# Attention and routed experts on one core: lookup and first gathers of the early tiles, and the last row maxima of a batch, moved in the engines' orders

## The chip, the cores and the metric

The kernel runs on one core of a Trainium2 chip. The metric is the device time of one execution in microseconds (us). The engines are TensorE (PE), VectorE (DVE), ScalarE (ACT), GpSimd (POOL) and SyncE (SP, which issues transfers). Each has its own list of instructions, works through it in order, and waits for the others at semaphores.

## The reference

The input x holds 8 batches of 256 rows of 256 numbers. Two blocks are computed, each added back to x.

```python
# block 1: 16 heads of 64, a context of 120 rows for each batch
q = layernorm(x) @ w_q;  k, v = context @ w_kv
x = x + tanh(g_xattn) * (softmax(q k^T / 8) v @ w_out + b_out)
# block 2: 8 experts, each row goes to its best two
logits = layernorm(x) @ Wr;  two largest of softmax(logits), weights scaled to sum 1
x = x + tanh(g_ffn) * sum over the two: weight * (W2[e] @ silu(W1[e] @ layernorm(x)))
```

## The kernel before

Attention goes batch by batch (batches 0 to 7). Matrix products are made of fp16 parts, a high and a low one of each operand, so most products are three matmuls per piece, and ACT and DVE split each result again (`q_high` and `q_low`, `k_high` and `k_low`, and so on). After the attention of a batch its rows are normed, `logits` (PE) and `choose` (DVE) pick two experts for each row, and `route` and `scatter` write the row numbers into a table by expert. The expert work is cut into 39 tiles of 128 rows of one expert each. The first 13, the early tiles, take rows of batches 0 to 4 only, so that they can start beside the attention of the last batches. Tiles 0 to 9 are interleaved with the attention by hand; the rest run in a loop that PE fills.

How a tile finds its rows: `count_tiles` (DVE, three stages) counts the rows of each expert; its last stage, `place_tiles`, eight small operations (lines 1425 to 1433), gives the block of the table for each tile. `find_rows` (POOL, line 686) gathers these blocks into `found`. `find_T` (PE, lines 1909 and 1910) transposes them into a PSUM bank, `row_ids` (DVE, lines 1485 and 1486) copies row numbers and gates out of it, and `tile_experts` (DVE, line 1443 on) writes each tile's expert, which SP reads to load its weights. Then `tile_gather` (POOL, line 700) fetches a tile's rows and `tile_T` (PE, line 1919) transposes them.

The order of every engine is written out by hand, as a loop over a counter p whose body is a list of calls such as `row_max(p + 1, 3)`; a call outside its batches does nothing. So one place in the list holds for every batch: with PE at p, `values(p, 3, 1)` is the last unit of attention of batch p, `row_scores(p + 1, 3)` the last scores of batch p + 1, from which their row maxima come, `logits(p - 1)` the choice of batch p - 1, and `q_product(p + 2, ...)`, `k_product(p + 2, ...)` and `v_product(p + 1, 1)` already make q, k and v of coming batches.

The row maxima are `row_max(b, 3)` on DVE: a reduction of 128 x 960 scores in PSUM (line 1367), and two small operations that split the result in two bf16 parts (lines 1377 and 1378). `max_T(b, 1)` on PE (line 1770) transposes them for `col_scores`.

The results of PE's small products (q, k, v, logits, `find_T` and others, called jobs) share three PSUM banks in rotation. A job may begin when the job three places ahead of it in PRODUCT_ORDER has left its bank, which DVE tells by `job_free`, counted in the order of FREE_ORDER. So `v_product` ("Vb" of batch p + 1) waits until `q_low` has emptied "Q1" of batch p + 2; in batch 0 q and v come without low parts of the weights, and `v_product(1, 1)` also waits for `weight_low(0, 3, 1)` on DVE (line 1190), the low part of the v weights:

```python
def bank_free(name, b):
    if (name, b) in JOBS.before:
        pe.wait_ge(job_free, JOBS.freed(*JOBS.before[name, b]))
    return j_bank[JOBS.bank(name, b)]
```

`values` (PE, the product of probabilities and v, into o_bank) waits until DVE's `norm_o` (lines 1387 and 1390) has emptied it for the unit before. `p_low` (POOL, line 608) and `split_low` (POOL, lines 653 to 657) make low parts of the probabilities and of the expert weights.

Of the kernel before, what the change touches and what calls it, by code (L numbers as in the profile page):

```python
# [67 lines left out]

PRODUCT_ORDER = (("Awq", 4), ("Q3", 2), ("X2T", -1), ("Q1", 2), ("LG", -1), ("Ka", 2), ("Vb", 1), ("OT0a", 0), ("MT1", 1),
                 ("OT1b", 0), ("FE", -2), ("Kb", 2), ("A3", 2), ("OT0b", 0), ("Q2", 2), ("RK", -1), ("PJ1", 0),
                 ("FL", -30), ("XT", 3), ("PJ0", 0), ("Actx", 3), ("MT0", 2), ("Awk", 3), ("AM", 2), ("OT1a", 1),
                 ("Va", 2), ("Q0", 3),)
FULL_ORDER = (("Awq", 4), ("Q3", 2), ("X2T", -1), ("Q1", 2), ("LG", -1), ("Ka", 2), ("Vb", 1), ("OT0a", 0), ("MT1", 1),
              ("OT1b", 0), ("FE", -2), ("Kb", 2), ("A3", 2), ("OT0b", 0), ("Q2", 2), ("RK", -1), ("FL", -30),
              ("PJ1", 0), ("XT", 3), ("PJ0", 0), ("Actx", 3), ("MT0", 2), ("Awk", 3), ("AM", 2), ("OT1a", 1), ("Va", 2),
              ("Q0", 3),)
HIGH_ORDER = (("Q3", 1), ("Q1", 1), ("Ka", 1), ("Vb", 0), ("OT0a", -1), ("OT1b", -1), ("OT0b", -1), ("Kb", 1),
              ("Q2", 1), ("XT", 2), ("OT1a", 0), ("Va", 1), ("Q0", 2),)  # L80
FREE_ORDER = (("OT0b", -1), ("RK", -2), ("Q2", 1), ("PJ1", -1), ("XT", 2), ("PJ0", -1), ("Awk", 2), ("MT0", 1),
              ("AM", 1), ("OT1a", 0), ("Awq", 3), ("Va", 1), ("Q0", 2), ("Q3", 2), ("X2T", -1), ("Actx", 3), ("Q1", 2),
              ("LG", -1), ("Ka", 2), ("FL", -22), ("Vb", 1), ("OT0a", 0), ("OT1b", 0), ("FE", -2), ("A3", 2),
              ("MT1", 1), ("Kb", 2),)

JOB_BANKS = 3
# [87 lines left out]
def build(nc, x, ctxT, wq, wkv, wo, bo, gx, gf, w1, w2, wr, out, xn2_dram, table, w1_dram):  # L174
    ctx = ExitStack()
    with ctx:
# [356 lines left out]
        def _(pool):  # L533
# [69 lines left out]
            def p_low(b, u, h):  # L603
                if not 0 <= b < B:
                    return
                g = UNITS * b + u
                pool.wait_ge(exp_done[h], g + 1)
                pool.tensor_tensor(pT[g % 2][:, 1, h, :], pT32[:, h, :], pT[g % 2][:, 0, h, :],  # L608
                                   ALU.subtract).then_inc(pT_low[h], 1)
# [112 lines left out]
            for p in range(-8, B + 3):  # L722
                p_low(p + 6, 2, 1)
                scatter(p + 4, 1)
                norm2_factors(p + 5)
                p_low(p + 6, 3, 0)
                tile_add(p + 4, 2)
                p_low(p + 6, 3, 1)
                split_low(p + 7, 0, 1)
                tile_gather(p + 6, 2)  # L730
                tile_gather(p, 12)
                split_low(p + 7, 0, 3)
                norm_factors(p + 8, 0)
                p_low(p + 7, 0, 0)
                tile_add(p + 1, 4)
                find_rows(p + 1, 1)
                tile_gather(p + 6, 3)
                tile_add(p + 4, 3)
                tile_add(p + 1, 5)
                p_low(p + 7, 0, 1)  # L740
                tile_gather(p + 4, 9)
                find_rows(p + 4, 0)
                tile_add(p + 5, 0)
                constants(p + 8)
                split_low(p + 7, 1, 2)
                tile_add(p, 7)
                split_low(p + 7, 1, 3)
                p_low(p + 7, 1, 0)
                tile_gather(p + 6, 4)
                p_low(p + 7, 1, 1)  # L750
                tile_add(p + 1, 6)
                tile_add(p - 3, 8)
                norm_factors(p + 8, 1)
                tile_gather(p + 5, 6)
                tile_gather(p + 5, 7)
                tile_gather(p + 7, 0)
                tile_gather(p + 4, 10)
                weight_low(p + 8, 0, 0)
                residual(p + 6, 1)
                tile_gather(p + 6, 5)  # L760
                tile_add(p + 5, 1)
                residual(p + 6, 0)
                norm_factors(p + 7, 2)
                weight_low(p + 8, 2, 1)
                tile_gather(p + 7, 1)
                p_low(p + 7, 2, 0)
                tile_gather(p + 5, 8)
                scatter(p + 5, 0)
                tile_gather(p + 2, 11)
# [321 lines left out]
        def _(dve):  # L1091
# [305 lines left out]
            def count_tiles(b, late, stage):  # L1397

                if b != (EARLY_B, B)[late] - 1:
                    return  # L1400
                (count_of_each, count_before, place_tiles)[stage](b, late)
# [125 lines left out]
            for p in range(-3, B + 25):  # L1527
# [37 lines left out]
                norm_o(p, 1, 1)  # L1565
                weight_low(p, 3, 0)
                count_tiles(p - 2, 0, 1)
                first_context(p + 2, 0)
                max_rows(p + 1, 0)
                x_stats(p + 2, 1)  # L1570
# [28 lines left out]
                tile_low(p - 21, 9)  # L1599
                x_stats(p + 1, 2)  # L1600
                norm2_rows(p - 1)
                count_tiles(p - 2, 0, 2)
                tile_low(p - 9, 7)
                tile_experts(p - 2, 0)
                tile_h_low(p - 21, 7, 0)
                weight_low(p, 3, 1)
                tile_gated(p - 21, 6)
# [4 lines left out]
                tile_h_low(p - 11, 6, 1)  # L1612
                tile_h_low(p - 6, 4, 0)
                choose(p - 1)
                row_max(p + 1, 3)
                k_low(p + 2, 0)
                row_ids(p - 22, 1)
                tile_h_low(p - 6, 4, 1)
# [10 lines left out]
                tile_gates(p - 23, 1)  # L1629
                tile_low(p - 25, 10)  # L1630
                o_low(p, 1, 1)
                row_ids(p - 2, 0)
                attn_scales(p + 2, 3)
                max_rows(p + 1, 1)
                split_low(p + 1, 1, 0)
# [21 lines left out]
        def _(pe):  # L1657
# [309 lines left out]
            for p in range(-4, B + 35):  # L1967
                attn_maxima(p + 4, 2)
                tile_down(p - 1, 1)
                values(p, 3, 0)  # L1970
                tile_T(p - 1, 5)
                q_product(p + 2, 3)
                norm2_T(p - 1)
                q_product(p + 2, 1)
                tile_up(p - 1, 2, 1)
                values(p, 3, 1)
                row_scores(p + 1, 3)
                logits(p - 1)
                k_product(p + 2, 0)
                v_product(p + 1, 1)  # L1980
                o_T(p, 0, 0)
                tile_T(p - 13, 8)
                tile_up(p - 15, 7, 1)
                col_scores(p + 1, 1)
                max_T(p + 1, 1)
                tile_up(p - 8, 4, 0)
                values(p + 1, 0, 0)
                tile_up(p - 1, 3, 0)
                o_T(p, 1, 1)
                tile_up(p - 1, 3, 1)  # L1990
                tile_up(p - 14, 7, 0)
                find_T(p - 2, 0)
                k_product(p + 2, 1)
                tile_up(p - 9, 5, 0)
                attn_maxima(p + 2, 3)
                tile_up(p, 1, 1)
                row_scores(p + 2, 0)
                tile_T(p - 15, 9)
                values(p + 1, 0, 1)
                o_T(p, 0, 1)  # L2000
                q_product(p + 2, 2)
                tile_T(p - 8, 6)
                col_scores(p + 1, 2)
                tile_T(p - 8, 7)
                row_scores(p + 2, 1)
                tile_down(p - 7, 2)
                ranks(p - 1)
                out_product(p, 1, 0)
                find_T(p - 30, 1)
                values(p + 1, 1, 0)  # L2010
                tile_up(p - 13, 6, 0)
                out_product(p, 1, 1)
                x_T(p + 3)
                tile_down(p - 35, 8)
                tile_up(p - 13, 6, 1)
                out_product(p, 0, 0)
                tile_T(p - 35, 10)
                tile_T(p, 2)
                out_product(p, 0, 1)
                tile_T(p, 3)  # L2020
                tile_down(p, 0)
                tile_up(p - 8, 4, 1)
                attn_maxima(p + 3, 0)
                values(p + 1, 1, 1)
                tile_up(p - 30, 9, 0)
                tile_down(p - 29, 6)
                col_scores(p + 1, 3)
                tile_up(p - 29, 8, 1)
                row_scores(p + 2, 2)
                tile_T(p + 1, 0)  # L2030
                max_T(p + 2, 0)
                tile_T(p + 1, 1)
                tile_up(p, 2, 0)
                tile_up(p - 27, 8, 0)
                tile_down(p - 8, 3)
                tile_down(p - 13, 5)
                attn_maxima(p + 3, 1)
                tile_T(p, 4)
# [12 lines left out]
                q_product(p + 3, 0)
                col_scores(p + 2, 0)
# [60 lines left out]
```

## Time and profile before

| what | us |
|---|---|
| median of 3 runs | 551.75 |
| lowest and highest of them | 543.99, 554.01 |
| the profiled execution | 552.16 |
| its span, first to last instruction | 549.7 |
| outside the span | 2.5 |

The profile is of one execution. Times are from the start of the span. A row of the timeline gives start, duration and engine, and in square brackets the time that the engine stood idle ahead of it and the instruction that ended the wait. Rows of one engine overlap a little, since an operation starts before the one ahead of it has drained. The granted clock is that of TensorE as a share of 2.4 GHz (0.50 is 1.2 GHz).

### The profile page before, as it was taken

The page shows a single profiled execution, that of the slowest core. Times are in us where ns is not written, and L with a number is a line of the kernel's source. Part 1 is how long each engine was busy: PE and PEld are TensorE (multiplying, and loading weights), DVE is VectorE, ACT ScalarE, POOL GpSimd, SP SyncE. Part 2 cuts the span into 40 slices and gives each one's busy share as a digit, 9 for nine tenths or more (in the row PEclk, how much of TensorE's full clock was granted, in tenths as well). Part 3 has the DMA queues.
Part 4 walks back from the last instruction along what each step waited for, and adds up shares of the span by engine and source line. Part 5 has one row for each costly group of instructions (what it writes and reads, how often), then busy time and mean ns, then how long its engine had stood idle before and what let it go on. Part 6 is the DMA issues. An engine that isn't in the chain of part 4 may idle for free.

```text
span 549.7 us, 17909 instructions
## 1 busy us (share of the span) xinstructions
PE 497.8 (91%) x6630; PEld 439.6 (80%) x6631; DVE 363.4 (66%) x858; ACT 371.4 (68%) x576; POOL 370.4 (67%) x385
## 2 busy tenths in 40 slices
PE   3988699999999999998797997999999999999995
PEld 2867579887888878787576885998898988989894
DVE  5897789898888989899994553653434434344441
ACT  1987989998989899888646365455455555555542
POOL 5499988898989898998978265523545445444343
PEclk9999889999999999999768799999999999999998
DMA  7952424072543516152347245786776767777622
GB/s 284 394 171 97 155 78 178 30 247 62 178 135 112 187 54 212 42 203 89 100 179 251 88 144 189 237 241 191 248 222 206 256 206 249 218 211 258 209 39 29
DMA packets 35041, 94.57 MB, mean 172 GB/s; under 512 B 4507, under 2 KB 24475, under 8 KB 27645
## 3 DMA queue, kind: packets, MB, share of 16 engines
q1 hardware_dynamic: 25812, 82.79, 42.9%
q0 software_dynamic: 8592, 10.81, 9.7%
q8 instruction: 40, 0.66, 0.5%
q10 hardware_dynamic: 576, 0.14, 0.1%
q14 instruction: 21, 0.17, 0.1%
HBM read 74.45 MB, written 19.28 MB: 171 GB/s over the span
## 4 chain that ended last, share of the span: by engine, by line
PE 34%; DMA 30%; issue 10%; DVE 9%; POOL 8%; ACT 7%; another core or an unknown queue 2%; POOLq 0%; ACTq 0%; SPq 0%; DVEq 0%
DMA out<-yt,row_of 28%; PE j_bank L1665 9%; PE o_bank L1665 7%; PE st_bank L1665 4%; PE j_bank L1801 4%; PE j_bank L1761 2%; PE max_pair L1857 2%; PE st_bank L1878 2%; POOL w2s L671 2%; ACT pT L863 2%; ACT w2s L906 1%; PE j_bank L1825 1%; ACT w_hi L962 1%; DMA w2s<-in_wq 1%
## 5 line engine op out<-in xcount | busy, mean ns | idle before, releaser
L711 POOL DMA_INDIRECT out<-yt,row_of x39 | 64.4, 1651 | 110.6 <-DMA out<-yt,row_of 88.3
L1503 DVE SCALAR_TENSOR_TENSOR hT<-hf,h_scale,hT 128x512 f16<-128x512 f32 x78 | 58.5, 752 | 94.9 <-ACT hT L995 94.3
L1665 PE MATMUL st_bank<-xsT,w_tile 128*128 128x128 f16 x1872 | 115.2, 222 | 0.9 <-issue 0.8
L1665 PE MATMUL o_bank<-w2s,hT 128*128 x936 | 110.9, 274 | 4.7 <-issue 3.5
L1665 PEld LDWEIGHTS st_bank<-xsT,w_tile 128*128 128x128 f16 x1872 | 110.5, 100 | 3.5 <-issue 1.9
L1665 PEld LDWEIGHTS o_bank<-w2s,hT 128*128 128x128 f16 x936 | 89.9, 98 | 17.3 <-issue 6.9
L989 ACT ACTIVATE hf<-st_bank,z_scale 128x512 f32<-128x512 f32 x78 | 53.0, 679 | 47.2 <-PE st_bank L1665 39.1
L608 POOL TENSOR_TENSOR pT<-pT 120x512 f16<-120x512 f32 x64 | 77.9, 1229 | 6.2 <-ACT pT L863 5.9
L995 ACT ACTIVATE hT<-hf,h_scale 128x512 f16<-128x512 f32 x78 | 56.3, 722 | 12.5 <-ACT hf L989 4.5
L862 ACT ACTIVATE pT<-st_bank,exp_bias,logit_scale 120x512 f32<-120x512 f32 x64 | 50.3, 786 | 20.8 <-PE st_bank L1881 11.9
L653 POOL TENSOR_SCALAR stage<-stage,upw 128x512 f32<-128x512 f32 x32 | 56.0, 1751 | 0.4 <-ACT w_hi L962 0.2
L863 ACT ACTIVATE pT<-st_bank,exp_bias,logit_scale 120x512 f16<-120x512 f32 x64 | 50.4, 787 | 0.0
L700 POOL DMA_INDIRECT xg<-xn,row_of x39 | 40.0, 1025 | 11.3 <-issue 9.8
L1801 PE MATMUL j_bank<-wos,oT 128*128 128x256 f16 x384 | 46.8, 278 | 0.0
L627 POOL DMA_INDIRECT table<-entry,slot x32 | 32.1, 1003 | 21.2 <-DVE entry L1347 14.4
L1665 PE MATMUL o_bank<-v,pT 120*128 120x65 f16 x768 | 35.3, 197 | 11.2 <-DVE o L1390 5.8
L970 ACT ACTIVATE xsT<-max_pair 128x256 f16<-128x256 f32 x39 | 14.9, 381 | 44.5 <-PE max_pair L1919 39.2
L1665 PEld LDWEIGHTS o_bank<-v,pT 120*128 120x128 f16 x768 | 30.4, 99 | 17.7 <-issue 16.3
L1665 PE MATMUL j_bank<-xnT,wqs 128*128 128x256 f16 x336 | 41.0, 272 | 2.5 <-issue 2.5
L1801 PEld LDWEIGHTS j_bank<-wos,oT 128*128 128x128 f16 x384 | 37.1, 99 | 4.7
L1665 PEld LDWEIGHTS j_bank<-xnT,wqs 128*128 128x128 f16 x336 | 31.9, 98 | 6.7 <-issue 3.2
L1367 DVE TENSOR_REDUCE max_pair<-max_pair 128x8 f32<-128x960 f32 x32 | 37.0, 1155 | 0.0
(218 smaller groups left out, 955.0 us busy)
## 6 DMA issues: line engine op xcount, KB each, us to landing
w_tile<-w_split SPq DMA_DIRECT2D x39, 1024.0 KB
stage<-in_w SPq DMA_DIRECT2D x16, 1024.0 KB, 5.2
w_split<-w_hi SPq DMA_DIRECT2D x8, 512.0 KB
w_split<-stage SPq DMA_DIRECT2D x8, 512.0 KB
out<-x SPq DMA_DIRECT2D x17, 128.0 KB
xin<-in_x SPq DMA_DIRECT2D x8, 256.0 KB
w2s<-in_wkv SPq DMA_DIRECT2D x2, 1024.0 KB, 12.2
xres<-in_x SPq DMA_DIRECT2D x16, 128.0 KB
```

What stands on the lines that cost most here:

```text
L608: pool.tensor_tensor(pT[g % 2][:, 1, h, :], pT32[:, h, :], pT[g % 2][:, 0, h, :], ALU.subtract).then_inc(pT_low[h], 1)
L653: chain.link(pool.tensor_scalar(chunk, chunk, upw[q % 2][:, i:i + 1], None, ALU.mult))
L700: pool.indirect_dma_start(out=xg[t % XG][:], out_offset=None, in_=xn2_dram[0:rows], in_offset=bass.IndirectOffsetOnAxis(row_of[:, t:t + 1] ...
L711: pool.indirect_dma_start(out=out[0:rows], out_offset=bass.IndirectOffsetOnAxis(row_of[:, t:t + 1], 0), in_=yt[t % XG][:], in_offset=None, ...
L862: nc.scalar.activation(pT32[:, h, :], st_bank[h][0:M, :], ACT.Exp, bias=exp_bias[0:M], scale=logit_scale[0:M])
L863: nc.scalar.activation(pT[g % 2][:, 0, h, :], st_bank[h][0:M, :], ACT.Exp, bias=exp_bias[0:M], scale=logit_scale[0:M]).then_inc(exp_done[h ...
L989: nc.scalar.activation(hf[par][:, cols], z_bank[a][:], ACT.Silu, scale=z_scale[:, bass.ds(t, 1)]).then_inc(silu_done, 1)
L995: nc.scalar.activation(hT[par][:, 0, 4 * a:4 * a + 4, :], hf[par][:, cols].rearrange("p (c n) -> p c n", c=4), ACT.Copy, scale=h_scale[:, ...
L1367: ins = nc.vector.tensor_reduce(both[:, t].rearrange("p (h c) -> p h c", h=2), max_pair[:, :, 0:HP * M].rearrange("p h (c m) -> p h c m", ...
L1503: nc.vector.scalar_tensor_tensor(out=hT[par][:, 1, 4 * a:4 * a + 4, :], in0=hf[par][:, 512 * a:512 * a + 512].rearrange("p (c n) -> p c n" ...
L1665: ins = pe.matmul(out, lhs[i](a), rhs[i](c), start=(i == 0 and a + c == 0), stop=(i == n - 1 and a == 1))
L1801: ins = pe.matmul(dst[:, 0:D], oT[t][:, a, ic, :], wos[:, c, ic, :], start=(ic + a + c == 0), stop=(ic == IC - 1 and a == 1))
```

## The change

No operation is added or taken away. `find_T(4, 0)` moves on PE from behind `o_T(6, 1, 1)` to right behind `logits(5)`, and its bank's place in the tables with it. On DVE `place_tiles` of the early tiles moves up behind the second stage of the count, `tile_experts` down behind `choose` of batch 5, `row_ids` up behind `choose`, and `row_max(p + 1, 3)` from behind `choose(p - 1)` to behind `norm2_rows(p - 1)`. On POOL `find_rows` and the gathers of tiles 0 and 1 move up.

```diff
 PRODUCT_ORDER = (("Awq", 4), ("Q3", 2), ("X2T", -1), ("Q1", 2), ("LG", -1),
+                 ("FE", -2), ("Ka", 2), ("Vb", 1), ("OT0a", 0), ("MT1", 1), ("OT1b", 0), ("Kb", 2),
-                 ("Ka", 2), ("Vb", 1), ("OT0a", 0), ("MT1", 1), ("OT1b", 0), ("FE", -2), ("Kb", 2),
...
 # gpsimd
                 p_low(p + 6, 3, 1)
+                find_rows(p + 4, 0)
                 split_low(p + 7, 0, 1)
...
                 p_low(p + 7, 0, 1)
+                tile_gather(p + 7, 0)
+                tile_gather(p + 7, 1)
                 tile_gather(p + 4, 9)
-                find_rows(p + 4, 0)
...
-                tile_gather(p + 7, 0)
...
-                tile_gather(p + 7, 1)
...
 # vector
                 count_tiles(p - 2, 0, 1)
+                count_tiles(p - 2, 0, 2)
...
                 norm2_rows(p - 1)
-                count_tiles(p - 2, 0, 2)
+                row_max(p + 1, 3)
                 tile_low(p - 9, 7)
-                tile_experts(p - 2, 0)
...
                 choose(p - 1)
-                row_max(p + 1, 3)
+                row_ids(p - 2, 0)
+                tile_experts(p - 2, 0)
                 k_low(p + 2, 0)
...
-                row_ids(p - 2, 0)
...
 # tensor
                 logits(p - 1)
+                find_T(p - 2, 0)
                 k_product(p + 2, 0)
...
-                find_T(p - 2, 0)
```

FULL_ORDER and FREE_ORDER change in the same way.

The first place is on DVE in the middle of the attention, as it comes in each of five batches. First before:

```order
L1387 RECIPROCAL rsum<-o_bank 128x4
L1390 TENSOR_TENSOR o<-o_bank,rsum 128x2x2x64
L1204 SCALAR_TENSOR_TENSOR qT<-j_bank,qT 128x512
L1313 MAX top<-j_bank 128x8 x2
L1318 MAX_INDEX j_bank<-top,j_bank 128x8 x2
L1321 TENSOR_TENSOR chosen<-iota,j_bank 128x32
L1328 TENSOR_REDUCE mask<-chosen 128x16
L1367 TENSOR_REDUCE max_pair<-max_pair 128x8
L1377 CAST nmp<-max_pair 128x4x4
L1378 TENSOR_TENSOR nmp<-max_pair,nmp 128x4x4
```

and now:

```order
L1367 TENSOR_REDUCE max_pair<-max_pair 128x8
L1377 CAST nmp<-max_pair 128x4x4
L1378 TENSOR_TENSOR nmp<-max_pair,nmp 128x4x4
L1387 RECIPROCAL rsum<-o_bank 128x4
L1390 TENSOR_TENSOR o<-o_bank,rsum 128x2x2x64
L1204 SCALAR_TENSOR_TENSOR qT<-j_bank,qT 128x512
L1313 MAX top<-j_bank 128x8 x2
L1318 MAX_INDEX j_bank<-top,j_bank 128x8 x2
L1321 TENSOR_TENSOR chosen<-iota,j_bank 128x32
L1328 TENSOR_REDUCE mask<-chosen 128x16
```

The three operations of `row_max` have moved ahead of `norm_o` (RECIPROCAL and TENSOR_TENSOR of o), `q_low` (the row on qT) and `choose` (MAX to the row on mask).

The second place is on DVE where the attention of batch 7 begins. Before, the copy of the transposed maxima (mT), the scales of the next weights (pw, upw) and `norm_o` come right behind the second stage of the count:

```order
L1262 CAST mT<-j_bank 128x256
L1293 TENSOR_REDUCE pw<-j_bank 128x2
L1295 TENSOR_SCALAR pw<-pw 128x2
L1296 TENSOR_SCALAR upw<-pw 128x2
L1387 RECIPROCAL rsum<-o_bank 128x4
L1390 TENSOR_TENSOR o<-o_bank,rsum 128x2x2x64
L1367 TENSOR_REDUCE max_pair<-max_pair 128x8
```

and now `place_tiles` stands ahead of them:

```order
L1425 TENSOR_SCALAR small<-small,row_id 128x8
L1426 TENSOR_REDUCE small<-small 128x1
L1427 TENSOR_SCALAR small<-iota,small 128x8
L1428 TENSOR_TENSOR small<-small 128x8
L1429 TENSOR_REDUCE small<-small 128x1
L1430 TENSOR_TENSOR small<-row_id,small 128x1
L1431 SCALAR_TENSOR_TENSOR small<-small 128x1
L1433 TENSOR_SCALAR blk<-small 128x1
L1262 CAST mT<-j_bank 128x256
```

Eight operations on `small` and `blk` have come ahead of mT, the scales and `norm_o`; they stood behind the copy into xn2T before.

The third place is on POOL, from `find_rows` (found) to the first gather (xg), before:

```order
L686 DMA found<-table,blk 13x2048 [waits scattered1,scattered0,blk_done]
L653 TENSOR_SCALAR stage<-stage,upw 128x512 [waits w2_high1]
L657 TENSOR_TENSOR w2s<-stage,w2s 128x512 [waits pool_chain]
L653 TENSOR_SCALAR stage<-stage,upw 128x512 [waits w2_high1]
L657 TENSOR_TENSOR w2s<-stage,w2s 128x512 [waits pool_chain]
L608 TENSOR_TENSOR pT<-pT 120x512 [waits exp_done0]
L608 TENSOR_TENSOR pT<-pT 120x512 [waits exp_done1]
L700 DMA xg<-xn,row_of 128x256 [waits rows_done,job_full,xn2_out0,xn2_out1]
```

and now:

```order
L686 DMA found<-table,blk 13x2048 [waits scattered1,scattered0,blk_done]
L653 TENSOR_SCALAR stage<-stage,upw 128x512 [waits w1_high0]
L655 TENSOR_TENSOR stage<-stage,w_hi 128x512 [waits pool_chain]
L653 TENSOR_SCALAR stage<-stage,upw 128x512 [waits w1_high1]
L655 TENSOR_TENSOR stage<-stage,w_hi 128x512 [waits pool_chain]
L608 TENSOR_TENSOR pT<-pT 120x512 [waits exp_done0]
L608 TENSOR_TENSOR pT<-pT 120x512 [waits exp_done1]
L700 DMA xg<-xn,row_of 128x256 [waits rows_done,job_full,xn2_out0,xn2_out1]
```

`find_rows` stands ahead of the split of the last first-layer weights (w_hi) instead of behind it, and the first gather ahead of the split of the second-layer weights (w2s).

## Rows read from the trace of the kernel before

**Rows 1.** The page: busy us, share of the span and instructions of each engine.

```profile
PE 497.8 (91%) x6630; PEld 439.6 (80%) x6631; DVE 363.4 (66%) x858; ACT 371.4 (68%) x576; POOL 370.4 (67%) x385
```

**Rows 2.** Windows: busy us (instructions) by engine, then granted clock, DMA share, GB/s.

```profile
200.00:250.00 50.00, 48.55 (x739) 41.99 (x737) 43.71 (x110) 44.52 (x72) 45.39 (x45) 1.00 0.44 150
250.00:275.00 25.00, 19.70 (x235) 15.66 (x234) 23.58 (x66) 18.26 (x26) 23.12 (x25) 0.83 0.26 79
```

**Rows 3.** Timeline of all engines, `row_max(5, 3)`, `logits(3)`, `choose(3)`, `v_product(5, 1)`.

```profile
202.81 0.80 PE L1857 MATMUL max_pair<-kT,qT 64*128 64x120 f16 x24
...
203.18 0.17 DVE L1387 RECIPROCAL rsum<-o_bank 128x4 f32<-128x4 f32 x1
...
203.80 0.69 DVE L1204 SCALAR_TENSOR_TENSOR qT<-j_bank,qT 128x512 f16<-128x512 f32 x1
...
204.64 0.25 DVE L1313 MAX8 top<-j_bank 128x8 f32<-128x8 f32 x2
...
205.67 1.16 DVE L1367 TENSOR_REDUCE max_pair<-max_pair 128x8 f32<-128x960 f32 x1
205.71 1.46 PE L1665 MATMUL j_bank<-wkvs,ctxs 128*120 128x512 f16 x6
...
207.16 0.65 DVE L1204 SCALAR_TENSOR_TENSOR kT<-j_bank,kT 128x480 f16<-128x480 f32 x1
```

**Rows 4.** Timeline of all engines, where `row_max` of batch 1 has its scores.

```profile
78.24 1.27 DVE L1190 SCALAR_TENSOR_TENSOR wkvs<-w2s,up,wkvs 128x1024 f16<-128x1024 f32 x1
...
78.38 0.80 PE L1857 MATMUL max_pair<-kT,qT 64*128 64x120 f16 x24
...
80.39 1.46 PE L1665 MATMUL j_bank<-wkvs,ctxs 128*120 128x512 f16 x6
```

**Rows 5.** Timeline of PE, attention of batches 6 and 7 and the first tile.

```profile
258.74 0.52 PE L1665 MATMUL o_bank<-v,pT 120*128 120x65 f16 x12
...
265.32 1.85 PE L1825 MATMUL j_bank<-wrs,xn2T 128*128 128x8 f32 x8
...
273.97 0.37 PE L1770 MATMUL j_bank<-identb,nmp 128*128 128x128 bf16 x2 [2.53 <-DVE nmp L1378]
...
275.91 0.28 PE L1909 MATMUL j_bank<-ident,found 13*128 13x13 f32 x1
...
283.65 0.56 PE L1665 MATMUL o_bank<-v,pT 120*128 120x65 f16 x12
...
289.45 0.66 PE L1919 MATMUL max_pair<-ident,xg 128*128 128x128 f32 x4
```

**Rows 6.** Timeline of DVE, same stretch: the count and `place_tiles`.

```profile
258.17 0.42 DVE L1390 TENSOR_TENSOR o<-o_bank,rsum 128x256 f32<-128x256 f32 x1
...
265.10 0.22 DVE L1425 TENSOR_SCALAR small<-small,row_id 128x8 f32<-128x8 f32 x1
...
266.06 0.17 DVE L1428 TENSOR_TENSOR small<-small 128x8 f32<-128x8 f32 x1
...
266.46 0.81 DVE L1430 TENSOR_TENSOR small<-row_id,small 128x1 f32<-128x1 f32 x1
267.30 1.07 DVE L1431 SCALAR_TENSOR_TENSOR small<-small 128x1 f32<-128x1 f32 x1
```

**Rows 7.** Timeline of POOL, same stretch: small operations, a split, lookup, first gather.

```profile
257.07 0.19 POOL L639 TENSOR_TENSOR ln_b<-ln_b 128x2 f32<-128x2 f32 x1
...
266.08 1.17 POOL L655 TENSOR_TENSOR stage<-stage,w_hi 128x512 f16<-128x512 f32 x1
...
269.68 1.04 POOL L686 DMA_INDIRECT found<-table,blk  x1 [0.20 <-issue]
...
279.82 1.06 POOL L700 DMA_INDIRECT xg<-xn,row_of  x1 [0.16 <-issue]
```

**Rows 8.** DMA issues from 240 to 330 us: the lookup, with its us to landing.

```profile
found<-table,blk POOLq DMA_INDIRECT x1, 3.4
```

**Rows 9.** Windows, columns as in rows 2: a stretch in which the granted clock fell.

```profile
60.00:75.00 15.00, 10.46 (x121) 8.34 (x121) 11.43 (x22) 13.74 (x20) 13.62 (x15) 0.77 0.12 44
```

More of the change, by code:

```diff
@@ L64 @@
 RSQRT_MAGIC_HALF = float(0x5F3759DF - (1 << 22) - (1 << 30))
-PRODUCT_ORDER = (("Awq", 4), ("Q3", 2), ("X2T", -1), ("Q1", 2), ("LG", -1), ("Ka", 2), ("Vb", 1), ("OT0a", 0), ("MT1", 1),
-                 ("OT1b", 0), ("FE", -2), ("Kb", 2), ("A3", 2), ("OT0b", 0), ("Q2", 2), ("RK", -1), ("PJ1", 0),
+PRODUCT_ORDER = (("Awq", 4), ("Q3", 2), ("X2T", -1), ("Q1", 2), ("LG", -1), ("FE", -2), ("Ka", 2), ("Vb", 1), ("OT0a", 0),
+                 ("MT1", 1), ("OT1b", 0), ("Kb", 2), ("A3", 2), ("OT0b", 0), ("Q2", 2), ("RK", -1), ("PJ1", 0),
                  ("FL", -30), ("XT", 3), ("PJ0", 0), ("Actx", 3), ("MT0", 2), ("Awk", 3), ("AM", 2), ("OT1a", 1),
                  ("Va", 2), ("Q0", 3),)
-FULL_ORDER = (("Awq", 4), ("Q3", 2), ("X2T", -1), ("Q1", 2), ("LG", -1), ("Ka", 2), ("Vb", 1), ("OT0a", 0), ("MT1", 1),
-              ("OT1b", 0), ("FE", -2), ("Kb", 2), ("A3", 2), ("OT0b", 0), ("Q2", 2), ("RK", -1), ("FL", -30),
+FULL_ORDER = (("Awq", 4), ("Q3", 2), ("X2T", -1), ("Q1", 2), ("LG", -1), ("FE", -2), ("Ka", 2), ("Vb", 1), ("OT0a", 0),
+              ("MT1", 1), ("OT1b", 0), ("Kb", 2), ("A3", 2), ("OT0b", 0), ("Q2", 2), ("RK", -1), ("FL", -30),
               ("PJ1", 0), ("XT", 3), ("PJ0", 0), ("Actx", 3), ("MT0", 2), ("Awk", 3), ("AM", 2), ("OT1a", 1), ("Va", 2),
@@ L82 @@
               ("AM", 1), ("OT1a", 0), ("Awq", 3), ("Va", 1), ("Q0", 2), ("Q3", 2), ("X2T", -1), ("Actx", 3), ("Q1", 2),
-              ("LG", -1), ("Ka", 2), ("FL", -22), ("Vb", 1), ("OT0a", 0), ("OT1b", 0), ("FE", -2), ("A3", 2),
+              ("LG", -1), ("FE", -2), ("Ka", 2), ("FL", -22), ("Vb", 1), ("OT0a", 0), ("OT1b", 0), ("A3", 2),
               ("MT1", 1), ("Kb", 2),)
```

## The prediction

> **What bounds the kernel now.** I read the page's busy shares first, then the windows, then timelines of the stretches in which the edits stand. PE is busy 91% of the span, every other engine 66 to 68% [rows 1]. In the middle of the attention (200 to 250 us) PE is busy 48.55 of 50 us at the full clock, DVE 43.71 [rows 2]: there PE sets the pace, and what makes PE wait makes the kernel longer. From 250 to 275 us it is the other way round: DVE is busy 23.58 of 25 us, PE 19.70, and the granted clock is 0.83 [rows 2]. That is the end of batch 6 and the start of batch 7, with the count of the early tiles in it. The change touches both stretches, so I cost it in three places: batches 2 to 6, batch 1, batch 7.
>
> **Batches 2 to 6: `row_max` ahead of `norm_o`, `q_low` and `choose`.** The reader is to see two things in [rows 3]. Before, the reduction starts at 205.67, right behind `choose`, though its scores were done at 202.81 + 0.80 = 203.61; and the next product of v starts on PE at 205.71. That product waits for the bank that `q_low` empties (the row on qT, 203.80 to 204.49), 1.2 us ahead of it. In the new order DVE is free for the reduction at 203.18, where `norm_o` stood, and idles until 203.65 for the scores (0.04 for the signal, an estimate). `row_max` takes from 205.67 to 207.16, 1.49 us, so it ends at 205.14. `norm_o` takes 203.18 to 203.80, 0.62: 205.76. `q_low` takes 0.69: 206.45. PE, due at 205.71, starts at about 206.5. So PE gets a new wait of 0.75 us. Bounds: 0.6, if the scores' end is modelled late, and 0.9, if the wait also costs a weight load. Queued behind `v_product` on PE are `o_T`, the column scores and `max_T`. `o_T`, behind 205.71 + 1.46 = 207.17 before and 0.75 later now, needs `choose` done: that takes 204.64 to 205.67, 1.03 us, and now ends near 207.4, so it adds nothing. `k_low` (207.16) comes near 207.45, and what waits for it on PE comes later still by the same wait. What is gained is that the maxima are ready at 205.14 and not at 207.16; but `max_T` stood behind the column scores, and these behind `o_T`, which no earlier than 207 follows the product of v, so nothing waited for them. PE has hardly idle time here to take the wait into (1.45 us in 50 [rows 2]). Five batches have this place (`choose` of batches 0 to 4): 5 x 0.75 = 3.75 us, bounds 3.0 and 4.5.
>
> **Batch 1.** There is no `choose` yet, but `row_max(1, 3)` now stands ahead of `weight_low(0, 3, 1)`, the row on wkvs: 78.24, 1.27 us [rows 4]. The scores end at 78.38 + 0.80 = 79.18, so DVE idles from 78.24 to 79.22, reduces and splits until 80.71, and ends the weights' low part at 81.95. `v_product(1, 1)` needs that part and is due at 80.39: a wait of 1.6 us (1.4 to 1.8). In batch 0 `row_max` only changes places with one `q_low`, and what PE needs next waits for both: nothing.
>
> **Batch 7: lookup and early tables.** PE waits 2.53 us for the row maxima at 273.97 [rows 5], since `place_tiles` and `tile_experts` stand ahead of `choose` and `row_max`. That wait is what the edit can win. But `place_tiles` doesn't go away: it moves to where mT, the weights' scales and `norm_o` follow. Its eight operations last from 265.10 to about 268.5 (the seventh ends at 267.30 + 1.07, the last is a short one), 3.4 us, of which two on a single column take 0.81 and 1.07, while the one on 128x8 beside them takes 0.17 [rows 6]. The long ones fall beside a split and a `p_low` on POOL (266.08, 1.17 us); in the new place POOL has operations of 0.2 us (257.07) [rows 7]. Taking the surplus of the two away, 3.4 - 0.64 - 0.90 is 1.86; I take 1.8 us. The `norm_o` behind it ends at 258.17 + 0.42 [rows 6], and `values` on PE starts at 258.74 [rows 5], with no slack: PE comes 1.8 us late from there on. `find_T` (0.3 us from 275.91 on) now also stands ahead of `max_T`. Sum at `max_T`: 1.8 + 0.3 - 2.53, about -0.4 us. Bounds: -2.2, if `place_tiles` falls into time that DVE had to spare, and +1.2, if it costs its 3.4 us here too. I take -0.4.
>
> The Trainium skill bears on this term ("SBUF — State Buffer", section "Who interferes with whom"): VectorE and GpSimd share a pair of SBUF ports, and a DVE operation with two SBUF inputs blocks against a GpSimd operation that reads SBUF, whole instruction by whole instruction. The trace agrees [rows 6, 7]: the two long operations have two SBUF inputs. By that rule the term is the -0.4 above; if the durations belonged to the operations themselves, it would be +1.2, and the sum 1.6 us higher.
>
> The rest of the edit I cost at nothing. `find_rows` issues near 261 instead of 269.68 [rows 7], (where the `p_low` ahead of it ends, an estimate) and lands 3.4 us later [rows 8], near 265.5; `find_T` comes behind `logits(5)`, which before ran from 265.32 to 267.17 [rows 5] and now comes later: PE doesn't wait for it. The first gather was issued at 279.82 and first used by PE at 289.45 [rows 5, 7], and PE's place for it isn't moved: an earlier gather wins nothing, since nobody waited for it. It now waits on POOL for `row_ids`, near 271, with the split of w2s and two `p_low` queued behind it. These come later by two gathers, 2 x 1.06, less the lookup's 1.04 that went ahead, some 1 to 1.5 us. The `values` that need that `p_low` come at 283.65 [rows 5], which I estimate as 2 to 3 us behind it; if that cover were gone, up to 1.5 us would show. SP has the same work in the same order.
>
> **Sum.** 3.75 + 1.6 - 0.4 = 4.95 us. The profiled execution took 552.16 us, of which 549.7 are the span, and lies 0.4 above the median of 551.75. So 557.1 on its own scale, 556.7 on that of the median. All lower bounds give 3.0 + 1.4 - 2.2 = +2.2, all upper ones 4.5 + 1.8 + 1.2 = +7.5: 554 to 559.3.
>
> **Rivals.**
> - *The waits are hidden.* PE's order is a chain through ACT and POOL too; if another engine makes PE wait later in each batch, 0.75 us ahead of it costs nothing. For it: ACT is busy 44.52 of 50 us and POOL 45.39 [rows 2]. Against it: PE's 48.55 of 50 leaves 1.45 us, and the waits in it are there already; a new one comes on top. Then only batch 7 counts: 552.16 - 0.4 - 0.4, 551.4.
> - *Faster: the maxima come in time.* Place: `max_T` at 273.97. If `place_tiles` costs nothing where it stands now, and `q_low` still empties its bank in time, the 2.53 us go, less 0.3 for `find_T`: -2.2, or 549.6. It decides if DVE reaches `q_low` ahead of 205.71 in its batch. Against it: the reduction can't begin ahead of 203.61, and 1.49 + 0.62 + 0.69 from there is 206.4.
> - *Slower: the clock falls in batch 1.* From 60 to 75 us PE is busy 10.46 of 15 us and the granted clock is 0.77 [rows 9]: there the matmuls went from 2.4 to 1.2 GHz and back. The new wait of 1.6 us at 80.39 comes soon after. A stretch like that one loses 0.23 x 15, 3.5 us: 560.2. Against it: the work ahead of 80.39 is dense. The Trainium skill ("TensorE: Matmul & The Clock Gate", section "What's actually happening") has the clock of an array that idled halved; by that rule the wait in batch 1 speaks for this rival, the shorter ones for nothing.
>
> **How the numbers follow.** The forecast has 0.58, the hidden waits 0.20, faster 0.13, the clock 0.09. The forecast's own range is 554 to 559.3. The three runs of before lie between 543.99 and 554.01, so the median of a few runs moves by some us by itself; the range takes that in, the faster case and most of the clock case: 547 to 562. About 2% (11 us) is what a measurement of this kernel can tell from no change. Below 540.7 no case reaches except by that spread, 0.02; above 562.8 only the clock case with the upper bounds, 0.05; within 2%: 0.93.
>
> **What would show it.** Right: in the profile after, PE has an idle time of 0.6 to 0.9 us ahead of `v_product` in five batches, and one of 1.4 to 1.8 near 80.4; the period of a batch grows by about as much; `max_T` of batch 7 no longer waits for nmp, but `values` ahead of it waits for `norm_o`; `place_tiles` takes under 2 us; PE doesn't wait at `find_T`. Wrong: if the product of v starts as before behind `row_max`, if the waits are there but the batches keep their period, or if the first tile's `tile_T` comes more than 2 us earlier relative to the start of batch 7.

## The result and the profile after

| | median us | lowest and highest | runs |
|---|---|---|---|
| changed kernel | 555.65 | 551.71, 562.50 | 22 |
| kernel before, beside it | 551.92 | 543.99, 558.78 | 22 |

The ratio is 1.0112, with a 95% interval from 1.0084 to 1.0141: slower, by less than 2%. The ratio leaves out every execution more than 1.5% above the shortest of its own kernel, which here takes 10 of the 22 from the kernel before and one from the changed kernel, while the medians, 3.7 us or 0.7% apart, hold them all; so the ratio shows a larger loss than the medians, here and in some rows below. The forecast was 556.7 us and "within 2%". The number fits; its three terms do not all, and two of their errors cancelled.

The profiled execution of the changed kernel took 551.83 us, with a span of 549.8, just as long as that of before. It is one of the shortest executions of this kernel, so the spans say nothing. What a single pair of traces does show is where PE waits, and how long each stretch takes.

The page's busy line, which answers to [rows 1]:

```profile
PE 493.1 (90%) x6630; PEld 434.4 (79%) x6631; DVE 363.1 (66%) x858; ACT 371.8 (68%) x576; POOL 369.8 (67%) x385
```

Windows, columns as in [rows 2] and [rows 9]: batch 1, the middle of the attention, the start of batch 7.

```profile
75.00:100.00 25.00, 22.47 (x324) 19.02 (x321) 20.45 (x41) 19.01 (x31) 17.68 (x14) 0.93 0.35 128
200.00:250.00 50.00, 46.97 (x678) 39.63 (x675) 42.44 (x106) 43.47 (x68) 45.15 (x49) 1.00 0.32 110
250.00:275.00 25.00, 21.59 (x311) 17.68 (x309) 23.23 (x66) 19.89 (x31) 21.77 (x26) 0.93 0.34 115
```

From 200 to 250 us PE now lacks 3.03 us of its 50, and lacked 1.45 [rows 2]. The timeline of PE and DVE at the place of [rows 3], one batch as it comes now:

```profile
210.40 0.81 PE L1857 MATMUL max_pair<-kT,qT 64*128 64x120 f16 x24
211.24 1.17 DVE L1367 TENSOR_REDUCE max_pair<-max_pair 128x8 f32<-128x960 f32 x1 [0.39 <-PE max_pair L1857]
...
212.95 0.42 DVE L1390 TENSOR_TENSOR o<-o_bank,rsum 128x256 f32<-128x256 f32 x1
213.29 0.68 DVE L1204 SCALAR_TENSOR_TENSOR qT<-j_bank,qT 128x512 f16<-128x512 f32 x1
...
214.03 1.51 PE L1665 MATMUL j_bank<-wkvs,ctxs 128*120 128x512 f16 x6 [0.56 <-DVE qT L1204]
```

DVE idles 0.39 us for the scores, reduces, and comes to `q_low` only at 213.29; PE's product of v stands until that has emptied its bank. The same bracket, 0.56 us behind qT, stands at 116.31, 148.98 and so on to 246.54, five times, and 0.28 us behind oT (0.29 once) ahead of the first out product of each of these batches. A batch now takes (208.16 - 110.44) / 3 = 32.57 us between transposes of xn (line 1814), and took (200.57 - 105.26) / 3 = 31.77:

```profile
110.44 0.63 PE L1814 MATMUL j_bank<-ident,xn 128*128 128x128 f32 x4
...
208.16 0.63 PE L1814 MATMUL j_bank<-ident,xn 128*128 128x128 f32 x4 [0.32 <-ACT xn L897]
```

Batch 1, timeline of all engines and then of PE alone, answers to [rows 4]:

```profile
80.05 1.17 DVE L1367 TENSOR_REDUCE max_pair<-max_pair 128x8 f32<-128x960 f32 x1 [0.97 <-PE max_pair L1857]
...
81.52 1.16 POOL L608 TENSOR_TENSOR pT<-pT 120x512 f16<-120x512 f32 x1 [0.67 <-ACT pT L863]
81.55 2.21 DVE L1190 SCALAR_TENSOR_TENSOR wkvs<-w2s,up,wkvs 128x1024 f16<-128x1024 f32 x1
```

```profile
83.91 2.78 PE L1665 MATMUL j_bank<-wkvs,ctxs 128*120 128x512 f16 x6 [2.53 <-DVE wkvs L1190]
```

The wait is there, but 2.53 us long, and the six matmuls behind it take 2.78 us, where they took 1.46 [rows 4].

Batch 7, the timelines of DVE (answers to [rows 6]), POOL [rows 7] and PE [rows 5]:

```profile
266.13 0.23 DVE L1425 TENSOR_SCALAR small<-small,row_id 128x8 f32<-128x8 f32 x1
...
267.25 0.20 DVE L1430 TENSOR_TENSOR small<-row_id,small 128x1 f32<-128x1 f32 x1
267.49 0.16 DVE L1431 SCALAR_TENSOR_TENSOR small<-small 128x1 f32<-128x1 f32 x1
...
267.68 0.15 DVE L1433 TENSOR_SCALAR blk<-small 128x1 int32<-128x1 f32 x1
...
268.55 0.29 DVE L1295 TENSOR_SCALAR pw<-pw 128x2 uint32<-128x2 uint32 x1
268.88 1.07 DVE L1296 TENSOR_SCALAR upw<-pw 128x2 int32<-128x2 int32 x1
```

```profile
267.67 2.26 POOL L608 TENSOR_TENSOR pT<-pT 120x512 f16<-120x512 f32 x2
270.13 1.04 POOL L686 DMA_INDIRECT found<-table,blk  x1 [0.20 <-issue]
...
280.47 1.06 POOL L700 DMA_INDIRECT xg<-xn,row_of  x1 [1.39 <-PE j_bank L1761]
```

```profile
268.24 2.81 PE L1665 MATMUL j_bank<-wkvs,ctxs 128*120 128x512 f16 x6 [1.31 <-DVE mT L1262]
...
276.20 1.03 PE L1825 MATMUL j_bank<-wrs,xn2T 128*128 128x8 f32 x8
277.16 0.28 PE L1909 MATMUL j_bank<-ident,found 13*128 13x13 f32 x1
...
277.48 1.50 PE L1665 MATMUL j_bank<-wkvs,ctxs 128*120 128x512 f16 x6
279.24 0.66 PE L1761 MATMUL j_bank<-ident,o 128*128 128x128 f32 x4 [0.25 <-DVE chosen L1321]
...
280.84 0.28 PE L1770 MATMUL j_bank<-identb,nmp 128*128 128x128 bf16 x2
...
296.94 0.66 PE L1919 MATMUL max_pair<-ident,xg 128*128 128x128 f32 x4
```

`place_tiles` takes 1.70 us (266.13 to 267.83), `find_T` doesn't wait, and `max_T` has no wait any more. At the product of v at 268.24 the clock is down (2.81 us for six matmuls, granted clock 0.50 from 269.3 to 271.3 us). Between `logits(5)` and `max_T` the clock stays at its upper level: line 1825 takes 1.03 us, and took 1.85 [rows 5]. For this and for batch 1, two windows of the kernel before, and one more row of its PE timeline:

```profile
75.00:100.00 25.00, 25.00 (x394) 22.14 (x395) 22.66 (x52) 22.74 (x37) 18.65 (x21) 1.00 0.44 154
265.30:274.00 8.70, 6.17 (x37) 4.58 (x36) 8.15 (x26) 4.61 (x7) 8.27 (x8) 0.70 0.43 143
```

```profile
267.03 2.79 PE L1665 MATMUL j_bank<-wkvs,ctxs 128*120 128x512 f16 x6
```

There the granted clock was 1.00 in batch 1, and 0.70 from `logits(5)` to `max_T`.

### The profile page after: what moved, and what is told of

It reads as the page before. It is cut to its first block and busy times, and to the rows that moved or that the text cites. A ratio compares the mean times of both kernels' runs of the same rounds, so it can differ in the third digit from the quotient of the medians.

```text
span 549.8 us, 17909 instructions
## 1 busy us (share of the span) xinstructions
PE 493.1 (90%) x6630; PEld 434.4 (79%) x6631; DVE 363.1 (66%) x858; ACT 371.8 (68%) x576; POOL 369.8 (67%) x385
## 3 DMA queue, kind: packets, MB, share of 16 engines
HBM read 74.45 MB, written 19.28 MB: 170 GB/s over the span
## 5 line engine op out<-in xcount | busy, mean ns | idle before, releaser
L1665 PE MATMUL st_bank<-xsT,w_tile 128*128 128x128 f16 x1872 | 112.9, 220 | 0.8 <-issue 0.7
L1665 PE MATMUL o_bank<-w2s,hT 128*128 x936 | 109.8, 273 | 3.6 <-DVE yt L1512 1.6
L1665 PEld LDWEIGHTS st_bank<-xsT,w_tile 128*128 128x128 f16 x1872 | 108.1, 98 | 3.2 <-issue 2.0
L608 POOL TENSOR_TENSOR pT<-pT 120x512 f16<-120x512 f32 x64 | 75.5, 1189 | 12.2 <-ACT pT L863 11.9
L1801 PEld LDWEIGHTS j_bank<-wos,oT 128*128 128x128 f16 x384 | 36.7, 99 | 6.2 <-DVE oT L1202 1.9
```

The costliest lines, as they stand in the source:

```text
L1665: ins = pe.matmul(out, lhs[i](a), rhs[i](c), start=(i == 0 and a + c == 0), stop=(i == n - 1 and a == 1))
L1801: ins = pe.matmul(dst[:, 0:D], oT[t][:, a, ic, :], wos[:, c, ic, :], start=(ic + a + c == 0), stop=(ic == IC - 1 and a == 1))
```

## The experiments

My theory: `row_max` in its new place costs the two waits (batch 1, and batches 2 to 6), and the lookup's edits cost nothing or win. The rivals: the lookup and `place_tiles` cost it, the waits being hidden; and that one of the two waits alone makes it.

**1. `row_max` back, the rest of the change kept; `row_max` alone moved; `row_max` early in batch 7 only.** All three edits move the one line:

```diff
# a1, from the changed kernel
-                 row_max(p + 1, 3)
                  tile_low(p - 9, 7)
...
                  choose(p - 1)
+                 row_max(p + 1, 3)
                  row_ids(p - 2, 0)
                  tile_experts(p - 2, 0)
# a2, from the kernel before
                  norm2_rows(p - 1)
+                 row_max(p + 1, 3)
                  count_tiles(p - 2, 0, 2)
                  tile_low(p - 9, 7)
...
                  choose(p - 1)
-                 row_max(p + 1, 3)
# a3, from the changed kernel: early for p + 1 == 7, else as in a1
```

> The changed kernel with row_max of every batch back behind choose; lookup, tables and gathers stay moved. Theory 1 (the place of row_max costs in batches 1 to 6: about 4 us in batch 1 and 0.8 us in each of five more; the moved lookup costs nothing): the waits of PE ahead of v_product are gone and the period of a batch is 31.7 us again; 1 to 3 us faster than before, ratio 0.995 to 0.998. Rival 2 (the moved lookup and gathers cost, place_tiles ahead of mT and norm_o above all): still 3 us or more slower than before, ratio above 1.005.

> The kernel before with only row_max of every batch moved to where the change has it. Theory 1: the full waits in batches 1 to 6, 8 us together, less up to 2.5 us that batch 7 wins at max_T: 5 to 8 us slower, ratio 1.010 to 1.015. Rival 2: no difference, ratio 0.997 to 1.003.

> The changed kernel with row_max early in batch 7 alone; batches 0 to 6 have it behind choose as before. Theory 1: no cost is left and the gain of batch 7 stays, 2 to 4 us faster than before, ratio 0.993 to 0.997. Rival 2: 3 us or more slower, ratio above 1.005. Rival 3 (batch 7 wins nothing that lasts, the tiles behind it take it back): ratio 0.999 to 1.001.

**2. `row_max` ahead of `choose`, but behind what PE waits for.** If the cost is that `weight_low`, `norm_o` and `q_low` come later, a place between `q_low` and `choose` keeps the edit's order of maxima and choice, and costs nothing. Made from the changed kernel (a4) and, the second time, from the kernel before (b4).

```diff
# a4; in b4 the line goes from behind choose(p - 1) to the same new place
-                 row_max(p + 1, 3)
                  tile_low(p - 9, 7)
                  tile_h_low(p - 21, 7, 0)
                  weight_low(p, 3, 1)
...
                  norm_o(p, 3, 1)
                  tile_gated(p - 1, 1)
                  q_low(p + 2, 1)
+                 row_max(p + 1, 3)
```

> The changed kernel with row_max behind norm_o, weight_low and q_low, but still ahead of choose, in every batch. If the wait is for the bank that q_low empties (and in batch 1 for the low part of the weights), as Theory 1 says, it is gone: periods of 31.7 us, ratio 0.993 to 0.999. If the wait came from choose being late, it stays: 0.5 us or more in each batch, ratio above 1.005.

> The kernel before with row_max of every batch behind q_low and ahead of choose, nothing else. Batch 7 wins the time of choose, 1.0 us, at max_T at most: ratio 0.997 to 1.000. Rival (the gain of the run a4_qlow_first comes from this place of row_max in every batch, not from the lookup): ratio 0.996 or less, 2 us or more faster, with shorter periods.

**3. One wait at a time.** In the kernel before, `row_max` early in batch 1 alone (b1) or in batches 2 to 6 alone (b2); from the changed kernel, `row_max` one step down (c1), which gives back batch 1's wait alone.

```diff
# b1; in b2 the condition is 1 <= p <= 5
+                 if p == 0:
+                     row_max(p + 1, 3)
                  count_tiles(p - 2, 0, 2)
                  tile_low(p - 9, 7)
...
                  choose(p - 1)
-                 row_max(p + 1, 3)
+                 if p != 0:
+                     row_max(p + 1, 3)
# c1
-                 row_max(p + 1, 3)
                  tile_low(p - 9, 7)
                  tile_h_low(p - 21, 7, 0)
                  weight_low(p, 3, 1)
+                 row_max(p + 1, 3)
```

> The kernel before with row_max early in batch 1 alone (ahead of the low part of the v weights). Theory 1: PE waits 2.5 us ahead of v_product(1, 1), as in the changed kernel; with that alone 2.5 us slower than before (ratio near 1.005), 4 us (1.007) where the clock also falls behind the wait. Rival (a wait of one batch is taken in later): ratio 0.998 to 1.002.

> The kernel before with row_max early in batches 2 to 6 alone. Theory 1: a wait of 0.56 us ahead of each of five v_products and 0.8 us more in each period: 4 us slower, ratio 1.006 to 1.009. Rival (batch 1 is nearly all of the loss): ratio 0.999 to 1.003.

> The changed order with row_max moved by one place only, behind the low part of the v weights, so batch 1's wait is gone and that of batches 2 to 6 (for q_low) stays. Theory (both waits cost, batch 1's the more): PE doesn't wait for L1190 at v_product(1, 1), the 0.56 us waits for qT stay in five batches, the batch period stays near 32.5; some 3 to 4 us faster than the changed kernel, within 1.5 us of the kernel before. Rival (batch 1 costs nothing by itself, only the later batches do): as slow as the changed kernel, 3 to 4 us over the kernel before.

**4. The gathers of tiles 0 and 1 back at their old places,** in the version a4; and the version a4 and the changed kernel again, beside c1.

> The kernel of the run a4_qlow_first with the gathers of tiles 0 and 1 back at their places of before, the lookup still early. If the earlier gathers win nothing, as the prediction said, the same time as that run, within 1 us. Rival: they are what its gain comes from, and 2 us or more of it are lost.

> The version with row_max behind the low part of the v weights, norm_o and q_low, ahead of choose, a second time. If its gain over the kernel before is real, the median is again 2 to 3 us below that of before; if it was scatter, within 1 us of it.

> The changed kernel itself on the same chip as the two above, so that they compare directly: 4 to 6 us over the kernel before. If chips differ more than the edits do, it lies within 2 us of it.

What was measured. "Beside" is the median of the kernel before, measured beside the others on the same chip (b1 to b4 on another chip than the rest); the ratio with its 95% interval is to that kernel. Each row has 12 executions, but a2 and b1 have 6 and b2 has 7.

| label | median us | beside | ratio |
|---|---|---|---|
| a1 | 549.01 | 549.92 | 1.0016 [0.9970, 1.0063] |
| a2 | 558.03 | 549.92 | 1.0182 [1.0093, 1.0271] |
| a3 | 547.75 | 549.92 | 1.0016 [0.9971, 1.0061] |
| a4 | 547.39 | 549.92 | 0.9963 [0.9908, 1.0017] |
| b1 | 555.17 | 551.22 | 1.0149 [1.0085, 1.0212] |
| b2 | 553.97 | 551.22 | 1.0131 [1.0065, 1.0196] |
| b3 | 550.63 | 551.22 | 1.0041 [0.9989, 1.0093] |
| b4 | 549.39 | 551.22 | 1.0016 [0.9972, 1.0061] |
| c1 | 554.28 | 551.38 | 1.0002 [0.9955, 1.0049] |
| c2 (a4 again) | 547.39 | 551.38 | 0.9956 [0.9918, 0.9993] |
| c3 (changed again) | 555.14 | 551.38 | 1.0062 [1.0019, 1.0104] |

The executions scatter by some us, so I measured four stretches in each trace, from start to start of rows: from the scores of batch 1 (line 1857, near 79 us) to the first transpose of xn (line 1814); three batches from there; from the start of the count (DVE, line 1404) to `max_T` of batch 7; and from the same start to the first product of tile 0 (line 1665, xsT with w_tile).

| kernel | batch 1 | three batches | count to `max_T` | count to tile 0 |
|---|---|---|---|---|
| before | 26.88 | 95.31 | 19.42 | 38.61 |
| changed | 31.24 | 97.72 | 17.00 | 36.52 |
| changed again (c3) | 29.32 | 97.65 | 16.81 | 39.95 |
| a1 | 26.88 | 95.12 | 16.50 | 40.27 |
| a2 | 29.59 | 97.64 | 18.63 | 38.27 |
| a3 | 26.87 | 95.13 | 16.95 | 40.08 |
| a4 | 26.88 | 95.16 | 16.84 | 36.31 |
| a4 again (c2) | 26.87 | 95.13 | 16.82 | 36.27 |
| b1 | 31.27 | 95.31 | 19.44 | 38.61 |
| b2 | 26.87 | 97.67 | 19.28 | 37.97 |
| b3 | 27.64 | 95.27 | 16.80 | 36.68 |
| b4 | 26.88 | 95.37 | 19.16 | 38.51 |
| c1 | 27.38 | 97.56 | 16.81 | 36.26 |

What follows. The first two columns move only with the place of `row_max` in their batches, whatever else the kernel has: 0.8 us per batch, and in batch 1 either 2.4 to 2.7 us or 4.4. b3 alone has 0.8 us more in batch 1 with `row_max` where a4 has it, and that bears the theory out from another side: there `weight_low` began at 78.46 us, 0.10 behind a split on POOL (line 655, 78.36), and took 2.13 us in its old place. c1, whose `row_max` still stands ahead of `q_low`, has 0.5 more. So the rival that the waits are hidden falls, and so does the one that the lookup makes the loss: without `row_max`'s move (a1) it is gone, and with that move alone (a2) it is larger. Each wait alone costs (b1, b2), so neither makes it by itself. The third column moves only with the lookup's edits: 16.5 to 17.0 us with them, wherever `row_max` stands (a1, a3, a4), and 18.6 to 19.4 without them (a2, b1, b2, b4). The place behind `q_low` by itself, in the kernel before (b4), gives a ratio of 1.0016, so a4's gain doesn't come from that place alone.

Not every expected time came. a1 was expected 1 to 3 us under the kernel before and a3 2 to 4; by the medians they are 0.9 and 2.2 under it, by the ratio level with it. b2 cost 2.8 us by the medians where 4 was expected, and b1 4.0 where 2.5, or 4 with the fallen clock, was; their ratios, 1.0131 and 1.0149, lie above what was expected, as a2's does, and b4's, for which 0.997 to 1.000 was.

c1 does in its trace what was expected: there is no wait at 81.20, and five of 0.56 stay. Timeline of DVE and PE of c1:

```profile
78.98 1.27 DVE L1190 SCALAR_TENSOR_TENSOR wkvs<-w2s,up,wkvs 128x1024 f16<-128x1024 f32 x1
80.17 1.15 DVE L1367 TENSOR_REDUCE max_pair<-max_pair 128x8 f32<-128x960 f32 x1
```

```profile
81.20 1.46 PE L1665 MATMUL j_bank<-wkvs,ctxs 128*120 128x512 f16 x6
...
112.43 1.50 PE L1665 MATMUL j_bank<-wkvs,ctxs 128*120 128x512 f16 x6 [0.56 <-DVE qT L1204]
```

Its time is unclear: level with the kernel before by the ratio, as expected, but 2.9 us above it by the medians and only 0.9 below c3. So is that of b3: its median is 0.6 us under the kernel before and a4's was 2.5 under, with intervals that overlap. What the early gathers are worth was not settled; the prediction costed them at nothing, and in b3's trace the first product of tile 0 comes 0.4 us later behind the count than in a4's.

The version a4 keeps the whole change but that place. In its timeline of DVE and PE the product of v starts without a wait:

```profile
203.64 0.69 DVE L1204 SCALAR_TENSOR_TENSOR qT<-j_bank,qT 128x512 f16<-128x512 f32 x1
204.25 1.16 DVE L1367 TENSOR_REDUCE max_pair<-max_pair 128x8 f32<-128x960 f32 x1
...
205.55 1.46 PE L1665 MATMUL j_bank<-wkvs,ctxs 128*120 128x512 f16 x6
```

Both times its median was 547.39, 2.5 and 4.0 us under the kernel before; the second interval ends at 0.9993, the first at 1.0017. It is faster than the changed kernel by 7.8 us beside it (555.14), and than the kernel before by about 0.4%, at the edge of what these runs tell.

## Why the prediction came out as it did

**Batches 2 to 6: right in mechanism and in size.** Forecast was that the product of v starts 0.75 us later in five batches, because `q_low` comes behind the reduction. Counted from the start of the scores, it starts at 3.63 us (214.03 - 210.40) and started at 2.90 (205.71 - 202.81 [rows 3]): 0.73 later. The bracket says 0.56, as it counts from the end of the product ahead, which the start overlapped by 0.17 before. A further wait, 0.28 for `o_T`'s low part ahead of the out product, was not in the working, but most of it is taken back by the end of the batch: the batch grows by 0.80, and five make 4.0 us where 3.75 was forecast. The scores' end was well modelled: DVE reduced at 211.24, 0.03 us behind 210.40 + 0.81.

**Batch 1: the place right, the term mis-sized, 1.6 forecast and 2.7 measured.** From the start of the scores the product of v starts at 4.71 us (83.91 - 79.20) and started at 2.01: 2.70 later, of which the bracket shows 2.53, beyond the upper bound of 1.8. The step that failed is the duration of `weight_low`. I took 1.27 us from [rows 4] for an operation that I had moved by 3 us. In its new place it starts beside POOL's `p_low` (81.52) and takes 2.21, 0.94 more, which is most of the difference of 1.1. Both have two SBUF inputs. The Trainium skill ("SBUF — State Buffer", section "Who interferes with whom") says that a VectorE operation with two SBUF inputs contends with a GpSimd operation that reads SBUF, and that it is the issue order that decides who blocks; the trace agrees, POOL having started 0.03 us ahead. I used this rule for `place_tiles`, where it helps the change, and not here, where it speaks against it.

**The clock in batch 1: the rival came true in some executions.** It had 0.09. Behind the wait of 2.53 us the product of v took 2.78 us in the changed kernel's trace and in b1's, 1.2 GHz for a while (granted clock 0.93 from 75 to 100 us, and 1.00 before), and the stretch lost 4.4 us. In a2 and in c3 about the same wait was followed by 1.48 us, and the stretch lost 2.7 and 2.4. So the fall itself cost 1.7 to 2.0 us; the 3.5 that this rival was priced at took a whole stretch of rows 9, in which PE was busy only 10.46 of 15 us. PE's timeline of a2, of c3 and of b1 (its lines are 3 higher):

```profile
84.12 1.48 PE L1665 MATMUL j_bank<-wkvs,ctxs 128*120 128x512 f16 x6 [2.54 <-DVE wkvs L1190]
```

```profile
82.40 1.48 PE L1665 MATMUL j_bank<-wkvs,ctxs 128*120 128x512 f16 x6 [2.27 <-DVE wkvs L1190]
```

```profile
84.18 2.78 PE L1668 MATMUL j_bank<-wkvs,ctxs 128*120 128x512 f16 x6 [2.53 <-DVE wkvs L1190]
```

What decides between the two is not shown.

**Batch 7: the term mis-sized, -0.4 forecast, -2.4 measured at `max_T`, just beyond the lower bound of -2.2.** Two steps of it failed. The first is what `place_tiles` costs PE. It takes 1.70 us (1.8 forecast), but one of the two stalls that I took out of it is still there: it falls on line 1296, 0.90 us longer than in other batches, and that line too stands ahead of `norm_o`. So PE is held back at two places, at the product of v, which waits for mT, and at `values`, which waits for `norm_o`, as I had named. The first profile shows only the former, since behind it the clock fell and the product of v took 2.81 us. c3, the same kernel, and the six others with the lookup's edits show both, 1.30 to 1.60 us and 0.97 to 1.06. PE's timeline of c3:

```profile
264.91 1.51 PE L1665 MATMUL j_bank<-wkvs,ctxs 128*120 128x512 f16 x6 [1.30 <-DVE mT L1262]
...
267.39 0.52 PE L1665 MATMUL o_bank<-v,pT 120*128 120x65 f16 x12 [0.97 <-DVE o L1390]
```

These `values` start 6.83 us behind the count in c3, and 4.19 before (258.74 [rows 5], the count's start at 254.55): 2.64 later, not 1.8. That `logits(5)` starts only 1.4 to 1.6 us later (12.20 to 12.36 behind the count in these traces, and 10.77 before) looks like the forecast, but by luck: before, PE also waited 0.62 us for `p_low` and then ran at 1.2 GHz just ahead of `logits(5)` (scores of line 1857 in 1.38 us, 0.80 in the changed kernel), and both are gone.

The second step is that I held the edit could win no more than the wait of 2.53 us at `max_T`. From `logits(5)` to `max_T` it is 4.64 us now and was 8.65, 4.0 less: 2.53 by the wait that is gone, less 0.32 for `find_T` and 0.25 for a wait at `o_T`; the rest, 2.05, is that the matmuls there run at 2.4 GHz (logits 1.85 to 1.03, the product of v 2.79 to 1.50), and ran at 1.2. I took PE's way to `max_T` at the durations of [rows 5], at the lower clock, as given. b1, which has none of the lookup's edits, shows how that hid a part of the wait: there the logits took 1.03 us, the wait for nmp was 3.21, and `max_T` came 19.44 us behind the count, as before. DVE set its time, and a faster PE only waited longer. That `row_max`'s early place does anything here falls too: with it late (a1) `max_T` comes just as soon. With it early, but `place_tiles` and `tile_experts` still ahead of `choose`, another release takes over the wait, that of the bank which `choose` empties; PE's timeline of a2:

```profile
280.93 0.28 PE L1770 MATMUL j_bank<-identb,nmp 128*128 128x128 bf16 x2 [2.82 <-DVE chosen L1321]
```

So the gain at `max_T` comes with the lookup's edits, and a2 and b4 point to the two calls that no longer stand ahead of `choose`; a kernel that moves these alone was not run.

**What became of these 2.4 us differs between executions.** To the first product of tile 0 they are kept in the changed kernel's first trace, in a4, b3, c1 and c2 (36.3 to 36.7 against 38.6), and lost in a1, a3 and c3 (39.95 to 40.27). Most of the loss is the clock: in these three PE came out of an idle time of 3.1 to 4.1 us at 1.2 GHz, and the 36 matmuls of the out product took 6.1 to 6.6 us; behind an idle time of 3.1 us they took 4.1 in a4, c1 and c2. PE's timeline of c3 and of a4:

```profile
287.71 0.82 PE L1665 MATMUL o_bank<-v,pT 120*128 120x65 f16 x12 [3.14 <-issue]
288.34 6.62 PE L1801 MATMUL j_bank<-wos,oT 128*128 128x256 f16 x36
```

```profile
281.50 0.53 PE L1665 MATMUL o_bank<-v,pT 120*128 120x65 f16 x12 [3.15 <-issue]
281.86 4.09 PE L1801 MATMUL j_bank<-wos,oT 128*128 128x256 f16 x36
```

The granted clock over these two rows is 0.60 in c3 (287.71 to 294.96 us) and 1.00 in a4 (281.50 to 285.95). From `max_T` to the transpose of tile 0's rows c3 takes 18.9 us and a4 16.1; another 0.9 go between that transpose and the product. Since c3 is the changed kernel itself, this differs from execution to execution and not by an edit; what decides it is not shown. On the median the lookup's edits alone (a1) are worth 0.9 us, which is within the scatter.

**The sum.** Measured in the traces: 2.4 to 4.4 for batch 1, 4.0 for batches 2 to 6, -2.4 at `max_T`, so +4.0 to +6.0; forecast 1.6 + 3.75 - 0.4 = +4.95; measured between the medians +3.7 and +3.8 (c3). Batch 1 was sized too low and batch 7's gain too low, and the two cancelled; that the sum came out near is in part luck. It is also open whether the rest of the kernel takes part of the loss back. From batch 1's scores to tile 0's first product the two traces of the changed kernel took 6.4 and 7.8 us longer than that of before; from there to the end of the span they took 249.4 and 253.5 us, and that of before 256.5. That rest scatters by some us in the other traces too, with and without the edits. Of the edits costed at nothing, `find_rows` and `find_T` behave so; the first gather is issued at 280.47, 16.6 us behind the count and 25.3 before, and its rows are still first used at 296.94, behind the attention that stands ahead of them in PE's order.

## What to carry to other kernels

When an operation moves ahead of others in an engine's order, price what it pushes back, by the bank or part that another engine takes from each of them; here a place further down, behind `q_low`, kept the gain and showed no cost. A duration read from a trace belongs to its place: ask what the other engine of the shared port runs in the new one, for each operation that is pushed, and not just for the one that is wanted. And a stretch in which the clock was halved hides part of what a removed wait is worth, and a new wait of some us may halve it elsewhere.

## What the runs showed of the hardware that was not expected

- `weight_low`, two SBUF inputs of 128x1024, took 2.21 us beside POOL's `p_low`, and 1.27 where it began ahead of it. POOL's next operation (line 653, 128x512) took 2.53 instead of 1.56 there, so it waited too.
- The stall beside POOL's `p_low` or split falls on small DVE operations too: in the kernel before on two operations of `place_tiles` on a single column [rows 6], in the changed one on line 1296, 128x2 with one SBUF input and constants, 1.07 us where it took 0.17 in the batches before. The Trainium skill ("SBUF — State Buffer", section "Who interferes with whom") names `tensor_scalar` among the operations that can take the shared pair of ports; this trace agrees. It doesn't fall on every operation: the reduction out of PSUM (line 1367) took 1.13 to 1.17 us in every trace, also where `p_low` began beside it (211.24 and 211.30 us in the changed kernel).
- The same wait of 2.5 us, at the same place in the program, was followed by 1.2 GHz in two executions and by 2.4 in another, and one of 3.1 to 3.2 us, ahead of the last out product before tile 0, by 1.2 GHz in c3 and a3 and by 2.4 in a4, c1 and c2. The Trainium skill ("TensorE: Matmul & The Clock Gate", section "What's actually happening") has the point at which the clock changes differ from run to run of one kernel; the traces agree.
